# Two layer norms in a row computed as one, and the early score maxima of an attention stage reordered

## The chip, the cores and the metric

The kernel runs on one Trainium2 chip, on 8 cores at once, with the same program on each. The metric is the device time of the slowest core in microseconds (us). Engines are named as in the profile: PE is TensorE, DVE is VectorE, ACT is ScalarE, POOL is GpSimd, SP is SyncE. Every engine runs its own instructions strictly in order; what orders them against each other are semaphores written out by hand.

## What is computed

The input is x with two sequences of 2048 rows of 128 channels. The layers, each added to x:

```python
x = x + 0.5 * _L0_ffn_ref(_layernorm(x))     # 8 experts, 512 wide, silu(x@wg) * (x@wu) @ wd
x = x + _L0_attn_ref(_layernorm(x), ...)     # 16 heads of 8, within 4 groups of 512 rows
x = x + 0.5 * _L0_ffn_ref(_layernorm(x))
x = x + 0.5 * _L1_ffn_ref(_layernorm(x))     # 16 experts, top 2, "MoE" below
x = x + _L1_attn_ref(_layernorm(x), ...)     # 8 heads of 64 over all 2048 rows, one K and V for all heads
x = x + 0.5 * _L1_ffn_ref(_layernorm(x))
```

The entry of the second attention normalises twice: the model calls `_L1_attn_ref` on `_layernorm(x)`, and inside it the first step is again a layer norm, there with a weight and a bias:

```python
xn = layer_norm(x, norm_w, norm_b)           # x is already _layernorm(x)
q = xn @ Wq
kv = xn @ Wkv
sim = einsum('bhid,bjd->bhij', q, k)
attn = softmax(sim)
```

## The kernel before

Each core owns 512 rows (one group) of a sequence of four groups, and computes the layers up to the MoE for all four groups g = 0 to 3, since the second attention needs K and V of every row. From the second attention on it works for its own group 0 alone.

**One step stream.** `layer0_*` on each engine runs over steps n = 0 to 290. In step n an engine does its part of a FFN step (n below 256), of a score pair of the first attention, and of the MoE half-rounds that `moe_at[n]` lists. A MoE round r has two halves; round r belongs to group r // 8 and expert pair r % 8, and groups 0 to 3 are rounds 0 to 31. Rounds up to 20 are spread between the FFN steps, one half in one or two steps. From n = 268, round 21, a step holds one whole round and no FFN.

**What a round does on each engine.** PE: gate and up projections (3 matmuls each, since weights and activations are split into two float16 parts), the down projection of round r - 5 (3 matmuls), a broadcast of the scores (1). DVE: `UC`, `GB`, `MH` (L1019, L1028, L1034), reading PSUM. ACT: a silu and the high half `MHH` of MH (L962). POOL: the low half `MHL` (L999), which the down projection waits for.

**Closings.** The rounds behind a group's last one also carry that group's closing, at the round offsets of the table `CM`. For group g the offset counts from round 8(g + 1). Offsets 5 to 11 are: the expert sum leaves PSUM on ACT (`YTM`, L967), is transposed on PE (L332), is added to X on DVE (L340), then `norm_stats` (bn_stats L250, bn_aggr L254 on DVE), `norm_rstd` (L261, L264 on POOL), `norm_apply` (L275 on DVE), which leaves the normalised rows in `xn`. In step `apply` the DVE at once takes the statistics of `xn` again (second norm), POOL makes a second reciprocal root, and step `apply2` applies it. Then `tr`, `hi`, `lo`: PE transposes (L287), ACT applies weight and bias (`XA`, L295) and makes the float16 high part (`XTH`, L298), DVE makes the low part (`XTL`, L306). Step `k` projects K (PE, then `KA` on ACT L986, `KB` on DVE L1064), step `v` projects V (ACT L990, DVE L1069). All these products use one PSUM bank, `C_BANK`, in turn: `claim_c` makes PE wait for the last reader of the user before.

**Early maxima.** The attention stage needs, for each of its 8 heads, the row maxima of 16 score tiles (position = 4 * key chunk + query tile). For each, PE makes a 128x512 score tile in one of two PSUM banks (L1158) and DVE reduces it (L1166); PE may run two tiles ahead of DVE. They run in the order `m_index`. 24 of them, 12 of head 0 and 12 of head 1, are issued early, in rounds 35 to 41, behind the MoE part of that half-round, by the table `early_count`. The attention stage `att1_*` then makes the others in its own step stream: head u's tile is made 22 steps ahead of the step that uses its head, so head 1's positions 12 to 15 fall in steps 6 to 9 of head 0. In step 10 DVE takes the maximum of head 1 over its 16 tiles (L1350, L1353), PE turns it (L1215) and DVE puts it in a row of `QB` (L1356), before head 1 starts at step 16. In a step PE's maximum comes before the step's own scores S (L1228, L1229); ACT makes exp twice (L1291, L1296), and of every four steps POOL splits three and DVE one (L1337, L1342). In step 3 of a head, DVE also splits the query of a later head (L1146, L1147), behind ACT's `Q1` copy (L1141).

Of the kernel before, what the change touches and what calls it, by code (L numbers as in the profile page):

```python
# [33 lines left out]
NG = STRIDE  # L34
# [25 lines left out]
def program(nc, d):  # L60
    ctx = ExitStack()
    with ctx:
# [166 lines left out]
        def nf_round(p, g, rnd):  # L229

            return nf(p, g) if p < 4 else (2 * g + rnd if p == 4 else 2 * NG + g)

# [12 lines left out]
        def norm_stats(v, p, g, rnd=0):  # L245

            r = nf_round(p, g, rnd)
            for i in range(TG):
                src = chain(p).xn[:, i:i + 1, :] if rnd else X[:, ds(g * TG + i, 1), :]
# [6 lines left out]
        def norm_rstd(pool, p, g, rnd=0):  # L256

            r = nf_round(p, g, rnd)
            pool.wait_ge(chain(p).sem["agg"], (r + 1) * TG)
            carry_pool()  # L260
            nc.gpsimd.tensor_scalar(chain(p).ve[:, :], chain(p).mv[:, :, 1], EPS, None, ALU.add)\  # L261
# [5 lines left out]
        def norm_apply(v, p, g, rnd=0):  # L267

            r = nf_round(p, g, rnd)
            v.wait_ge(chain(p).sem["rstd"], r + 1)  # L270
            if not rnd and nf(p, g):
                v.wait_ge(chain(p).sem["xp"], nf(p, g))
            for i in range(TG):
                src = chain(p).xn[:, i:i + 1, :] if rnd else X[:, ds(g * TG + i, 1), :]
# [3 lines left out]
        def norm_xn_wait(v, p, g, rnd=0):  # L278
            v.wait_ge(chain(p).sem["xn"], (nf_round(p, g, rnd) + 1) * TG)

        def norm_transpose(pe, p, g, bank):

            norm_xn_wait(pe, p, g, 1 if p == 4 else 0)
# [568 lines left out]
        CM = dict(evac=5, turn=6, add=6, stats=6, apply=7, apply2=8, tr=9, hi=9, lo=9, k=10, v=11)  # L852
# [140 lines left out]
        def moe_pool(pool, s, r, half, span):  # L993
# [101 lines left out]
        early_m, taken = {}, 0  # L1095
        for at, count in early_count.items():
            early_m[at] = early_list[taken:taken + count]
            taken += count
# [70 lines left out]
        def att1_early_pe(pe, s, r, half):  # L1169
# [5 lines left out]
            for u, pos in early_m.get((r, half), ()):  # L1175
# [11 lines left out]
        def att1_early_dve(v, s, r, half):  # L1187
            if (r, half) in early_q:
                query_dve(v, s, early_q[r, half], C_BANK)
            for u, pos in early_m.get((r, half), ()):  # L1190
                maximum_dve(v, s, u, pos)
# [623 lines left out]
```

## Time and profile before

| | |
|---|---|
| median of 3 runs | 1133.61 us (1133.25 to 1154.28) |
| the profiled execution's own time | 1134.03 us |
| its span on the slowest core (core 1) | 1132.3 us |
| spans of the 8 cores | 1126.6 to 1132.3 us |
| PE, DVE, ACT, POOL busy | 86%, 75%, 58%, 57% of the span |
| mean granted TensorE clock, core 1 | 0.959 |

The profile is one execution, read on its slowest core. Busy shares are means over the stages; what a change is worth in a stage is read from that stage's own rows. The span is 1.7 us below the execution's own time; the difference lies outside the first and last instruction.

### The profile page before, as it was taken

To read this page: it belongs to the slowest core of one execution; us is meant where nothing else is said; L and a number is where in the kernel's file an instruction comes from. 1 tells how busy PE (TensorE), PEld (TensorE's weight loads), DVE (VectorE), ACT (ScalarE), POOL (GpSimd) and SP (SyncE) were. 2 spreads that over 40 slices of the span, in tenths; PEclk is the share of its full clock that TensorE was granted. 3 is DMA by queue.
4 is the path that set the end of the run, shared out by engine and by line. 5 is a ranking of instruction groups with operands and counts; after the bars stand their busy time and mean duration, and the time that the engine had idled before them with its cause. 6 is when DMAs were issued, how large, how long until landed. Compare 5 with 4: busy or idle time off the path is not lost. (4 is left out here: it accounts for less than half of the span.)

```text
span 1132.3 us, 17539 instructions; the slowest of 8 cores (1126.6 to 1132.3 us)
## 1 busy us (share of the span) xinstructions
PE 975.3 (86%) x6022; PEld 423.5 (37%) x6022; DVE 848.0 (75%) x1527; ACT 657.0 (58%) x1102; POOL 641.7 (57%) x672
## 2 busy tenths in 40 slices
PE   4899899999889988998899999999776588889846
PEld 1344333333333333333333444444332144555522
DVE  5879678777887788777874646756788779899746
ACT  4665546666566666665667555555442177677813
POOL 3778876555555555554633566667353166666833
PEclk9999999999999999999999999999987699999967
DMA  9300000000000000000000000000000000000000
GB/s 238 109 11 1 1 1 1 1 1 1 1 1 1 1 1 1 1 1 1 1 1 1 2 1 1 1 1 1 1 1 0 0 1 1 2 1 2 1 1 10
DMA packets 16074, 11.46 MB, mean 10 GB/s; under 512 B 4176, under 2 KB 13296, under 8 KB 15984
## 3 DMA queue, kind: packets, MB, share of 16 engines
q1 hardware_dynamic: 15984, 10.33, 3.4%
q8 instruction: 48, 0.79, 0.3%
q14 instruction: 42, 0.34, 0.1%
HBM read 10.06 MB, written 0.26 MB: 9 GB/s over the span
## 5 line engine op out<-in xcount | busy, mean ns | idle before, releaser
L666 POOL TENSOR_TENSOR HL<-H,HH 128x512 f16<-128x512 f32 x256 | 297.4, 1169 | 263.7 <-ACT HH L638 261.1
L638 ACT CAST HH<-H 128x512 f16<-128x512 f32 x256 | 158.0, 617 | 17.8 <-DVE H L709 17.6
L1602 DVE TENSOR_REDUCE MX<-PS 128x2 f32<-128x1024 f32 x128 | 156.0, 1218 | 9.2 <-PE PS L1441 9.2
L629 ACT ACTIVATE SG<-PS 128x512 f32<-128x512 f32 x127 | 75.9, 598 | 139.4 <-PE PS L314 139.0
L697 DVE SCALAR_TENSOR_TENSOR SG<-SG,PS 128x512 f32<-128x512 f32 x127 | 86.8, 683 | 88.7 <-ACT SG L629 88.5
L709 DVE SCALAR_TENSOR_TENSOR H<-SG,PS 128x512 f32<-128x512 f32 x129 | 87.6, 681 | 83.2 <-PE PS L314 50.1
L1318 POOL TENSOR_TENSOR PL<-P,PH 128x512 f16<-128x512 f32 x96 | 116.7, 1234 | 58.5 <-ACT PH L1296 55.2
L626 ACT ACTIVATE SG<-PS 128x512 f32<-128x512 f32 x129 | 77.0, 597 | 116.1 <-PE PS L314 115.7
L1529 ACT ACTIVATE P<-PS 128x1024 f32<-128x1024 f32 x128 | 130.5, 1020 | 1.5 <-PE PS L1435 1.2
L312 PE MATMUL PS<-XTH,WG 128*128 128x512 f16 x256 | 97.9, 382 | 6.5 <-POOL WD L526 4.3
L312 PE MATMUL PS<-XTH,WU 128*128 128x512 f16 x256 | 98.9, 386 | 4.5 <-DVE H L709 3.6
L312 PE MATMUL PS<-HH,WD 128*128 128x512 f16 x256 | 97.3, 380 | 5.6 <-POOL HL L666 5.5
L1291 ACT ACTIVATE P<-PS 128x512 f32<-128x512 f32 x128 | 76.8, 603 | 40.8 <-PE PS L1229 38.7
L313 PE MATMUL PS<-XTL,WG 128*128 128x512 f16 x256 | 98.0, 383 | 0.0
L313 PE MATMUL PS<-XTL,WU 128*128 128x512 f16 x256 | 97.8, 382 | 0.0
L314 PE MATMUL PS<-XTH,WU 128*128 128x512 f16 x256 | 97.8, 382 | 0.0
L314 PE MATMUL PS<-XTH,WG 128*128 128x512 f16 x256 | 97.8, 382 | 0.0
L313 PE MATMUL PS<-HL,WD 128*128 128x512 f16 x256 | 97.3, 380 | 0.0
L314 PE MATMUL PS<-HH,WD 128*128 128x512 f16 x256 | 97.1, 379 | 0.0
L713 DVE TENSOR_TENSOR H<-SG,PS 128x512 f32<-128x512 f32 x127 | 86.0, 677 | 6.7 <-PE PS L314 5.7
L1166 DVE TENSOR_REDUCE MX<-PS 128x1 f32<-128x512 f32 x128 | 84.5, 680 | 3.9 <-PE PS L1158 3.3
L1158 PE MATMUL PS<-KA,Q 128*128 128x512 f16 x128 | 51.9, 414 | 30.3 <-DVE MX L1166 27.1
(255 smaller groups left out, 2081.4 us busy)
## 6 DMA issues: line engine op xcount, KB each, us to landing
WST<-in_L_ffn_Wg SPq DMA_DIRECT2D x8, 256.0 KB, 5.4
WST<-in_L_ffn_Wu SPq DMA_DIRECT2D x8, 256.0 KB, 5.4
WST<-in_L_ffn_Wd SPq DMA_DIRECT2D x8, 256.0 KB, 7.0
X<-in_L_attn_x SPq DMA_DIRECT2D x4, 256.0 KB, 6.7
RMD<-in_L_ffn_down_proj SPq DMA_DIRECT2D x1, 512.0 KB, 9.1
RWQ<-in_L_attn_Wq SPq DMA_DIRECT2D x1, 256.0 KB, 4.0
RWO<-in_L_attn_Wo SPq DMA_DIRECT2D x1, 256.0 KB, 6.5
out<-X SPq DMA_DIRECT2D x1, 256.0 KB, 2.3
```

The source lines that it names most:

```text
L312: nc.tensor.matmul(out, w[0], x[0], start=start, stop=False, **kw)
L313: nc.tensor.matmul(out, w[0], x[1], start=False, stop=False, **kw)
L314: return nc.tensor.matmul(out, w[1], x[0], start=False, stop=stop, **kw)
L638: nc.scalar.copy(HH[:, m % 4, :], H32[:, m % 4, :]).then_inc(s["hi"], 1)
L666: nc.gpsimd.tensor_tensor(HL[:, m % 4, :], H32[:, m % 4, :], HH[:, m % 4, :], ALU.subtract).then_inc(s["h"], 1)
L697: nc.vector.scalar_tensor_tensor(out=SG[:, n % 2, :], in0=SG[:, n % 2, :], scalar=1.0, in1=PS[:, ffn_bank(n, 0), :], op0=ALU.add, op1=ALU. ...
L709: nc.vector.scalar_tensor_tensor(out=H32[:, n % 4, :], in0=SG[:, n % 2, :], scalar=2.0, in1=PS[:, ffn_bank(n, 1), :], op0=ALU.mult, op1=AL ...
L713: nc.vector.tensor_tensor(H32[:, n % 4, :], SG[:, n % 2, :], PS[:, ffn_bank(n, 1), :], ALU.mult).then_inc(s["prod"], 1)
L1166: nc.vector.reduce_max(MX1[:, u % 4, i * NG + kc:i * NG + kc + 1], PS[:, M_BANK + t % 2, :], AX.X)\
L1318: nc.gpsimd.tensor_tensor(PL[:, st % RP, :], P1[:, st % 4, :], PH[:, st % RP, :], ALU.subtract).then_inc(s["plp"], 1)
L1529: nc.scalar.activation(P32[:, slot:slot + 2, :], PS[:, S0_BANK:S0_BANK + 2, :], ACT.Exp, scale=float(D0) ** -0.5).then_inc(s["p32"], 1)
L1602: nc.vector.reduce_max(MX[:, mu % 2, first:first + TG + 1:TG], PS[:, M0_BANK:M0_BANK + 2, :], AX.X)\
```

## The change

The two norms become one. For var the variance of x, the reciprocal root of (1 + EPS) * var + EPS * EPS gives both norms at once, so for the attention's entry (p == 4) POOL's L261 multiplies by 1 + EPS and adds EPS squared; the same instruction form, with a factor of 1, serves the other norms. `norm_stats`, `norm_rstd` and `norm_apply` lose their second round, for all four groups, and the closing loses its step `apply2`: `tr`, `hi`, `lo`, `k` and `v` come one round earlier, and the rounds end at 42.

The early maxima become 18: the 12 of head 0 first, then 6 of head 1. Each entry of `early_at` gives the half-round in which PE issues them, the one in which DVE reduces them, and how many. They stand at other places, some behind a transpose or projection on PE and ahead of its last reader on DVE. Head 1's positions 6 to 11, six tiles, are left to the attention stage, where they fall in steps 0 to 5.

```diff
         def norm_rstd(pool, p, g):
...
+            once = (1.0, EPS) if p != 4 else (1.0 + EPS, EPS * EPS)
+            nc.gpsimd.tensor_scalar(chain(p).ve[:, :], chain(p).mv[:, :, 1], *once, ALU.mult, ALU.add)\
...
-        CM = dict(evac=5, turn=6, add=6, stats=6, apply=7, apply2=8, tr=9, hi=9, lo=9, k=10, v=11)
+        CM = dict(evac=5, turn=6, add=6, stats=6, apply=7, tr=8, hi=8, lo=8, k=9, v=10)
...
-            for rnd, what in enumerate(("stats", "apply")):
-                gi = moe_closing(r, span, what)
-                if gi is not None:
-                    norm_rstd(pool, 4, gi, rnd)
+            gi = moe_closing(r, span, "stats")
+            if gi is not None:
+                norm_rstd(pool, 4, gi)
...
             gi = moe_closing(r, span, "apply")
             if gi is not None:
                 norm_apply(v, 4, gi)
-                norm_xn_wait(v, 4, gi)
-                carry_v()
-                norm_stats(v, 4, gi, 1)
-            gi = moe_closing(r, span, "apply2")
-            if gi is not None:
-                norm_apply(v, 4, gi, 1)
...
-        early_list = [(u, kc * TG + i) for kc in range(NG - 2) for u in range(EARLY) for i in range(TG)]
-        early_list += [(u, (NG - 2) * TG + i) for u in range(EARLY) for i in range(TG)]
-        early_count = {(35, 0): 2, (35, 1): 4, (36, 0): 4, (36, 1): 6, (38, 1): 2, (39, 1): 2, (40, 1): 2, (41, 1): 2}
+        early_list = [(0, t) for t in range(USTEPS - TG)] + [(1, t) for t in range(6)]
+        early_at = [((35, 0), (35, 0), 2), ((35, 1), (35, 1), 1), ((36, 1), (36, 1), 3), ((37, 1), (37, 1), 2),
+                    ((38, 1), (39, 0), 2), ((40, 0), (40, 0), 2), ((40, 1), (40, 0), 2), ((41, 1), (41, 0), 2),
+                    ((42, 1), (42, 0), 1), ((42, 1), (42, 1), 1)]
```

## Rows read from the trace of the kernel before

**Rows 1.** Spans and mean granted clock, the slowest core and its die.

```profile
core 1: 1132.3 us, clock 0.959
...
die 0 (median of its cores): 1129.3 us, clock 0.960
```

**Rows 2.** The page's 40 slices of the span: PE busy and granted clock, in tenths.

```profile
PE   4899899999889988998899999999776588889846
...
PEclk9999999999999999999999999999987699999967
```

**Rows 3.** Core 1 by stretch: length, busy PE, PEld, DVE, ACT, POOL (x instructions), clock, DMA.

```profile
780.00:800.00 20.00, 18.86 (x92) 8.70 (x91) 11.20 (x19) 11.92 (x21) 11.50 (x11) 1.00 0.01 2
840.00:850.00 10.00, 9.60 (x56) 4.37 (x55) 8.44 (x14) 5.91 (x11) 3.47 (x3) 1.00 0.01 2
870.00:900.00 30.00, 17.26 (x66) 6.14 (x64) 23.00 (x58) 4.14 (x8) 4.00 (x7) 0.67 0.00 0
920.00:940.00 20.00, 17.35 (x174) 10.40 (x172) 18.42 (x31) 15.10 (x30) 14.10 (x12) 1.00 0.00 1
```

**Rows 4.** Timeline of ACT in step 255: start, length, instruction, tiles, [idle before].

```profile
796.03 0.78 ACT L295 ACTIVATE XA<-PS,NB,NW 128x512 f32<-128x512 f32 x1 [0.75 <-PE PS L287]
```

**Rows 5.** Timeline of DVE, group 1's closing, rounds 23 to 25.

```profile
827.10 1.94 DVE L275 TENSOR_SCALAR XNm<-X,MVm,RSm 128x128 f32<-128x128 f32 x4 [1.25 <-POOL RSm L264]
...
830.39 0.72 DVE L1019 TENSOR_SCALAR UC<-PS,BU 128x512 f32<-128x512 f32 x1
...
832.35 2.80 DVE L275 TENSOR_SCALAR XNm<-XNm,MVm,RSm 128x128 f32<-128x128 f32 x4
```

**Rows 6.** Timeline of DVE, group 2's closing, rounds 31 to 34.

```profile
857.18 1.95 DVE L275 TENSOR_SCALAR XNm<-X,MVm,RSm 128x128 f32<-128x128 f32 x4
...
862.44 2.80 DVE L275 TENSOR_SCALAR XNm<-XNm,MVm,RSm 128x128 f32<-128x128 f32 x4
...
869.25 0.94 DVE L1034 SCALAR_TENSOR_TENSOR MH<-UC,GB 128x512 f32<-128x512 f32 x1
```

**Rows 7.** Timeline of POOL beside rows 6: MHL twice, then the last of the four groups.

```profile
862.13 2.51 POOL L999 TENSOR_TENSOR MHL<-MH,MHH 128x512 f16<-128x512 f32 x2
...
871.42 1.15 POOL L999 TENSOR_TENSOR MHL<-MH,MHH 128x512 f16<-128x512 f32 x1 [1.77 <-ACT MHH L962]
```

**Rows 8.** Timeline of DVE, rounds 35 to 43 and the first step of the attention stage.

```profile
880.01 3.73 DVE L1166 TENSOR_REDUCE MX<-PS 128x1 f32<-128x512 f32 x6 [0.94 <-PE PS L1158]
883.66 0.68 DVE L340 TENSOR_TENSOR X<-X,PS 128x512 f32<-128x512 f32 x1
...
887.41 1.11 DVE L275 TENSOR_SCALAR XNm<-X,MVm,RSm 128x128 f32<-128x128 f32 x4 [0.45 <-POOL RSm L264]
...
891.59 1.12 DVE L275 TENSOR_SCALAR XNm<-XNm,MVm,RSm 128x128 f32<-128x128 f32 x4 [0.45 <-POOL RSm L264]
...
895.39 0.69 DVE L306 TENSOR_TENSOR XTL<-XA,XTH 128x512 f16<-128x512 f32 x1 [1.49 <-ACT XTH L298]
...
898.32 0.68 DVE L1064 TENSOR_TENSOR KB<-PS,KA 64x512 f16<-64x512 f32 x1 [1.04 <-ACT KA L986]
...
901.69 2.68 DVE L1166 TENSOR_REDUCE MX<-PS 128x1 f32<-128x512 f32 x4 [0.93 <-PE PS L1158]
```

**Rows 9.** Timeline of PE: the last down projection, then two K matmuls.

```profile
878.14 0.63 PE L312 MATMUL PS<-MHH,MD 128*128 128x512 f16 x1
...
896.61 0.63 PE L313 MATMUL PS<-XTL,WK 128*128 128x512 f16 x1
897.03 0.63 PE L314 MATMUL PS<-XTH,WK 128*128 128x512 f16 x1
```

**Rows 10.** Timeline of PE in round 27, two matmuls at the full clock.

```profile
840.42 0.38 PE L313 MATMUL PS<-XTL,MG 128*128 128x512 f16 x1
840.64 0.38 PE L314 MATMUL PS<-XTH,MG 128*128 128x512 f16 x1
```

**Rows 11.** Timeline of DVE, step 3 of head 0 in the attention stage.

```profile
912.36 0.99 DVE L1146 COPY QB<-Q 64x512 f16<-64x512 f16 x1 [6.18 <-ACT Q L1141]
```

More of the change, by code:

```diff
@@ L243, in carry_v, with norm_stats @@
             nc.vector.tensor_copy(SPARE[0][:, 0:1], SPARE[0][:, 1:2])
-        def norm_stats(v, p, g, rnd=0):
-            r = nf_round(p, g, rnd)
+        def norm_stats(v, p, g):
+            r = nf(p, g)
             for i in range(TG):
-                src = chain(p).xn[:, i:i + 1, :] if rnd else X[:, ds(g * TG + i, 1), :]
+                src = X[:, ds(g * TG + i, 1), :]
                 nc.vector.bn_stats(chain(p).bst[:, i, :], src).then_inc(chain(p).sem["stats"], 1)
@@ L254, in norm_stats, with norm_rstd @@
                 nc.vector.bn_aggr(chain(p).mv[:, i, :], chain(p).bst[:, i, :]).then_inc(chain(p).sem["agg"], 1)
-        def norm_rstd(pool, p, g, rnd=0):
-            r = nf_round(p, g, rnd)
+        def norm_rstd(pool, p, g):
+            r = nf(p, g)
             pool.wait_ge(chain(p).sem["agg"], (r + 1) * TG)
             carry_pool()
-            nc.gpsimd.tensor_scalar(chain(p).ve[:, :], chain(p).mv[:, :, 1], EPS, None, ALU.add)\
+            once = (1.0, EPS) if p != 4 else (1.0 + EPS, EPS * EPS)
+            nc.gpsimd.tensor_scalar(chain(p).ve[:, :], chain(p).mv[:, :, 1], *once, ALU.mult, ALU.add)\
                 .then_inc(chain(p).sem["var"], 1)
@@ L265, in norm_rstd, with norm_apply, norm_xn_wait @@
                 .then_inc(chain(p).sem["rstd"], 1)
-        def norm_apply(v, p, g, rnd=0):
-            r = nf_round(p, g, rnd)
+        def norm_apply(v, p, g):
+            r = nf(p, g)
             v.wait_ge(chain(p).sem["rstd"], r + 1)
-            if not rnd and nf(p, g):
+            if nf(p, g):
                 v.wait_ge(chain(p).sem["xp"], nf(p, g))
             for i in range(TG):
-                src = chain(p).xn[:, i:i + 1, :] if rnd else X[:, ds(g * TG + i, 1), :]
+                src = X[:, ds(g * TG + i, 1), :]
                 nc.vector.tensor_scalar(chain(p).xn[:, i:i + 1, :], src, chain(p).mv[:, i, 0:1], chain(p).rs[:, i:i + 1],
                                         ALU.subtract, ALU.mult).then_inc(chain(p).sem["xn"], 1)
-        def norm_xn_wait(v, p, g, rnd=0):
-            v.wait_ge(chain(p).sem["xn"], (nf_round(p, g, rnd) + 1) * TG)
+        def norm_xn_wait(v, p, g):
+            v.wait_ge(chain(p).sem["xn"], (nf(p, g) + 1) * TG)
         def norm_transpose(pe, p, g, bank):
-            norm_xn_wait(pe, p, g, 1 if p == 4 else 0)
+            norm_xn_wait(pe, p, g)
             if nf(p, g):
@@ L1089, in program @@
         early_q = {(28 + u, 1): u for u in range(EARLY)}
-        early_list = [(u, kc * TG + i) for kc in range(NG - 2) for u in range(EARLY) for i in range(TG)]
-        early_list += [(u, (NG - 2) * TG + i) for u in range(EARLY) for i in range(TG)]
-        early_count = {(35, 0): 2, (35, 1): 4, (36, 0): 4, (36, 1): 6, (38, 1): 2, (39, 1): 2, (40, 1): 2, (41, 1): 2}
-        early_m, taken = {}, 0
-        for at, count in early_count.items():
-            early_m[at] = early_list[taken:taken + count]
+        early_list = [(0, t) for t in range(USTEPS - TG)] + [(1, t) for t in range(6)]
+        early_at = [((35, 0), (35, 0), 2), ((35, 1), (35, 1), 1), ((36, 1), (36, 1), 3), ((37, 1), (37, 1), 2),
+                    ((38, 1), (39, 0), 2), ((40, 0), (40, 0), 2), ((40, 1), (40, 0), 2), ((41, 1), (41, 0), 2),
+                    ((42, 1), (42, 0), 1), ((42, 1), (42, 1), 1)]
+        early_pe, early_dve, taken = {}, {}, 0
+        for at_pe, at_dve, count in early_at:
+            some = early_list[taken:taken + count]
+            early_pe[at_pe] = early_pe.get(at_pe, []) + some
+            early_dve[at_dve] = early_dve.get(at_dve, []) + some
             taken += count
@@ L1174, in att1_early_pe @@
                 query_pe(pe, s, u, C_BANK)
-            for u, pos in early_m.get((r, half), ()):
+            for u, pos in early_pe.get((r, half), ()):
                 if m_index[u, pos] == 0:
@@ L1189, in att1_early_dve @@
                 query_dve(v, s, early_q[r, half], C_BANK)
-            for u, pos in early_m.get((r, half), ()):
+            for u, pos in early_dve.get((r, half), ()):
                 maximum_dve(v, s, u, pos)
```

2 lines of the change are left out of this document (removed).

## The prediction

> **What bounds the kernel now.** I read the spans first. The slowest core is core 1, 3.0 us above the median of its die [rows 1], so a gain on all cores shows in full, and a few us can come or go by which core is last. Next the 40 slices [rows 2]: PE is near 90% busy everywhere but in four slices of 28.3 us each, from about 792 to 906 us, where it shows 7, 7, 6, 5 and its clock falls to 6. That is the stretch the change edits. The windows [rows 3] say who is last where: from 780 to 800 us PE is 94% busy at clock 1.00, and group 0's closing lies in that stretch; from 840 to 850 PE is 96% and DVE 84% busy, side by side; from 870 to 900 us DVE has 23.0 of 30 us and PE 17.3 at a mean clock of 0.67; from 920 on, in the attention stage, DVE is 92% busy. The chain of waits alternates in the same way: PE up to 800, DVE, POOL and PE by turns to 870, then DVE's reductions and the norm chain. So an us of DVE time is worth an us after 870, nearly that in the closings of groups 1 and 2, and little before 800.
>
> **The change part by part.**
>
> *Group 0 and the seam to the rounds without FFN.* The norm work itself goes from a stretch that PE bounds: worth 0. But `tr` leaves the half-round in which the route product also holds `C_BANK`, and K takes its place. The last FFN step's HH waited on ACT behind XA, 0.78, from 796.03 on [rows 4], and XTH, about as long as a KA copy; behind KA alone it begins about 0.7 earlier. V's turn leaves round 19, where it delayed the FFN norm's apply by about 0.5. I take -1.2; the bounds are 0 (PE has its own backlog there) and -2.0.
>
> *Group 1.* Behind the first apply, which ends at 829.04, DVE spends until 830.39 on statistics, 1.35, and later 2.80 on the second apply [rows 5]: 4.15 gone. The transposes now follow the first apply in round 24, and XTL would wait about 0.5 more for them than UC, GB and MH (2.05 together) cover, K likewise. I take -3.5. Bounds: 0 if PE is the one that is late, -4.2 if all of it counts.
>
> *Group 2.* From the first apply's end at 859.13 to the end of the last MH of all rounds at 870.19 [rows 6] are 11.06 us. After: XTL starts 2.68 behind the apply (as from 892.71 to 895.39 [rows 8], all at the lower clock) and takes 0.69, so 3.4, in which UC, GB and MH fit; GB and MH 1.4; KB starts 2.24 behind XTL (896.08 to 898.32) and takes 0.68, another 1.5 behind those two; GB and MH 1.4. Sum 3.4 + 1.4 + 1.5 + 1.4 = 7.7. That is -3.3 (bounds -1 and -4.2). The second applies took 2.80 in both groups, but 1.12 where POOL was idle [rows 5, 6, 8]; two MHL lie beside the long one [rows 7]. The four applies cost 1.11 by the idle row, so by that row these two groups give only 2 x (1.35 + 1.12) = 4.9 against 8.3 by their own rows. I go by their own, since MHL will still run there. The Trainium skill, SBUF — State Buffer, section "SBUF: two separate sides", has it that VectorE and GpSimd share a port pair as an exclusive lock and the loser waits for the whole instruction. By that rule the wait is MHL's and could move to the next DVE instruction that needs the pair, the reads from PSUM not among them; the sum by it is the same -8.3 removed.
>
> *The maxima between the last MH and the add.* Before: 870.19 to the add at 883.66 is 13.5 us, with 16 reductions at 0.61 each, 9.8 [rows 8], and PE's last down projection, whose operand POOL had done at 872.57 [rows 7], issued only at 878.14 [rows 9] because it stood behind ten score tiles. After: 3 tiles ahead of it, 5 behind. From the last MH: MHH about 0.65 (1.23 lie between MH and MHL, with a KA copy that will be gone), MHL 1.15 [rows 7], down projection three starts of 0.42 and 0.2 more, which ends about 3.4 behind the MH; tile 3 is ready 0.6 later and reduced 0.6 later, 4.65; tiles 4 to 7 take 3.1 with PE's 0.6 between some of them, 7.25; the turn lies in that. So the add begins 7.25 behind the MH. V's 0.43, which lay among the reductions, and KB are then ahead and counted above. -6.2. Bounds: -4 (the turn's transposes of 1.0 come after the last tile instead of beside it, and a slower PE), -8.
>
> *Group 3's norm.* From the first apply at 887.41 to the second at 891.59 [rows 8] 4.18 go, all on the chain. But the early tiles now stand in its gaps ahead of the chain's own steps. Four reductions, 2.45, stand between the apply and XTL, whose wait is 2.6: +0.1. Two stand ahead of KB: K's third matmul starts at 897.03, one start is 0.42 behind the last [rows 9], so the tiles are ready at 898.1 and 898.5, both reduced at 899.35 where KB began at 898.32 [rows 8]: +1.0. One stands ahead of V's DVE part: +0.5. The last hides under PE's next tile. Net -2.6. Bounds: -4.2 and -1.
>
> *Head 0 of the attention stage.* The six tiles left over cost DVE 3.7. Before, DVE idled 6.18 ahead of step 3's query part [rows 11]: three fit there. The other three meet DVE working without a gap from 912.36 on, and PE's scores of steps 5 to 9 now stand behind a tile that waits for DVE (two banks). Their price is 1.8, and 0.4 for ACT's Q copy coming behind two more tiles on PE: +2.1. DVE is 92% busy from there [rows 3], so nothing takes it back. Bounds: +0.6 (one more finds a gap) and +3.7.
>
> POOL's L261 with two operations instead of one is the same short instruction on 4 columns: 0. No DMA and no SP or POOL queue entry is moved; POOL loses 1.5 for each group.
>
> Sum: -1.2 - 3.5 - 3.3 - 6.2 - 2.6 + 2.1 = -14.7. The profiled execution took 1134.0, its span 1132.3 and 1.7 around it; 1134.0 - 14.7 = 1119.3, and against the median, 0.4 lower, 1118.9. I say 1119.
>
> **The clock.** PE starts matmuls of 512 columns 0.42 apart where the clock reads 0.50 and 0.22 apart at 1.00 [rows 9, 10], which are 1.2 and 2.4 GHz. A round of 10 is 4.2 or 2.2. The change takes waits out of the rounds and puts fewer tiles into 870 to 885, so PE will idle there more. The Trainium skill, TensorE: Matmul & The Clock Gate, section "What's actually happening", says the slow clock is the default state and activity lifts it; that speaks against thinning PE's work, and the trace agrees in direction: mean 0.67 between 870 and 900.
>
> **The rivals.**
> *A. Only the tail counts.* PE, not DVE, is late in groups 1 and 2: PE is 96% busy from 840 to 850 [rows 3], and one round at the lower clock costs 2.0 more. Then the 6.8 of these groups and the 1.2 go but for about 1: -1 - 6.2 - 2.6 + 2.1 = -7.7, 1126. Against it: two MHL stand in a row behind POOL's second norm [rows 7], and PE's down projections wait for them; that goes.
> *B. Slower than before.* The clock stays at 1.2 GHz from round 24 through head 0's first 12 steps. Ten rounds carry eight times 10 matmuls at +2.0 where half were low before, +8; a step's PE work (3 x 512 columns and 776 of AV) is 0.96 or 1.93 against a step of 1.4, +0.5 each, +6.5, and the K, Q and V projections about +3. The gain of 14.7 is reached at about 15 us of such loss; with all, 1137. It decides once eight rounds and twelve steps both run low. Against it: the change adds six tiles to those steps, and the attention stage reached 1.00 within 5 us.
> *C. Head 0 takes more back.* All six reductions and a slower split beside POOL land on PE's scores: +5 for +2.1, 1122. The first step after the table load shows such a stall already, 6.18 of DVE's time [rows 11]. It lies inside the likeliest case's own range.
> *D. Over 2% faster.* More than 22.7 us needs every term at its favourable bound (2.0 + 4.2 + 4.2 + 8 + 4.2 - 0.6 = 22.0) and core 1's 3.0 to go too.
>
> **How the numbers follow.** Likeliest (with C) 0.74, 1112 to 1124; A 0.16, 1124 to 1130; B 0.04, of which over 2% slower 0.02; D 0.06. From 1111 to 1127 leaves out about 0.2: part of A, all of B, nearly all of D. Two per cent is 22.7 us, about what a measurement of this kernel can tell from no change. Faster by more: 0.06; slower by more: 0.02; within: 0.92.
>
> **What would show it.** After: no L275 on XN as its own input and 4 stats groups fewer; in round 25 no PE wait for MHL; last MH to add about 7 us; add to head 0's first scores about 20.0 where it was 22.6; head 1's first row of maxima about 2 later behind the first scores. It is wrong if the last down projection still waits on tiles, if rounds 24 to 34 keep their length, or if the clock between 840 and 860 drops well below 0.9.

## The result, and the profile after

The joined norm and the new order of the maxima make the kernel about 1% faster: the ratio of after to before is 0.9898, with a 95% interval of 0.9856 to 0.9941, which on 1133.6 us is 1122 us. The median of the four executions of after, 1132.72 us, lies above the range of the prediction, because in two of them (1142.6 and 1204.05) some of the cores ran at a lower granted clock than in the other two, which took 1121.0 and 1122.84; such executions, and in a profile the cores at such a clock, are left out of every comparison below.

The profiled execution took 1121.0 us against 1134.03 before. The page of after begins:

```profile
span 1119.0 us, 17470 instructions; the slowest of 8 cores (1114.5 to 1119.0 us)
...
PE   4899899999889989999899999989878588888936
...
PEclk9999999999999999999999999999988699999968
```

The four weak slices [rows 2] have become 8, 7, 8 and 5, and the clock there still falls to 6. The spans say how even the cores are:

```profile
core 6: 1119.0 us, clock 0.963
...
die 1 (median of its cores): 1118.4 us, clock 0.964
```

Core 1 stood 3.0 over its die before [rows 1]; core 6 stands 0.6 over its own. So of the 13.3 us that the longest span lost, 2.4 are of that kind, and the work of a typical core became about 10.9 shorter. The windows of core 6 (length, busy PE, PEld, DVE, ACT, POOL with counts, clock, DMA share, GB/s) answer to [rows 3], the third and fourth moved 10 and 8 us earlier as the work moved:

```profile
780.00:800.00 20.00, 19.38 (x94) 8.72 (x93) 10.03 (x16) 12.10 (x23) 10.42 (x10) 1.00 0.01 2
840.00:850.00 10.00, 9.39 (x45) 4.08 (x43) 8.88 (x16) 6.00 (x11) 3.48 (x3) 1.00 0.01 2
860.00:890.00 30.00, 19.01 (x76) 6.85 (x74) 22.91 (x48) 6.97 (x12) 6.12 (x7) 0.67 0.00 0
912.00:932.00 20.00, 16.41 (x164) 9.79 (x161) 18.51 (x31) 14.63 (x29) 14.62 (x12) 1.00 0.01 2
```

In the third, DVE is as busy as before, PE has 1.8 us more work in the same 30 us, and the clock is the same 0.67: the stretch is shorter, and of the same kind. The timeline of DVE on core 6 (start, length, instruction, tiles, count, idle before it and its releaser) answers to [rows 5, 6, 8, 11]:

```profile
828.77 2.80 DVE L273 TENSOR_SCALAR XNm<-X,MVm,RSm 128x128 f32<-128x128 f32 x4 [1.21 <-POOL RSm L262]
...
856.69 2.80 DVE L273 TENSOR_SCALAR XNm<-X,MVm,RSm 128x128 f32<-128x128 f32 x4
...
866.42 0.95 DVE L1031 SCALAR_TENSOR_TENSOR MH<-UC,GB 128x512 f32<-128x512 f32 x1
...
870.38 3.08 DVE L1160 TENSOR_REDUCE MX<-PS 128x1 f32<-128x512 f32 x5 [0.88 <-PE PS L1152]
873.37 0.68 DVE L338 TENSOR_TENSOR X<-X,PS 128x512 f32<-128x512 f32 x1
...
877.15 1.11 DVE L273 TENSOR_SCALAR XNm<-X,MVm,RSm 128x128 f32<-128x128 f32 x4 [0.49 <-POOL RSm L262]
...
881.12 0.68 DVE L304 TENSOR_TENSOR XTL<-XA,XTH 128x512 f16<-128x512 f32 x1
883.85 1.29 DVE L1160 TENSOR_REDUCE MX<-PS 128x1 f32<-128x512 f32 x2 [2.05 <-PE PS L1152]
885.05 0.67 DVE L1055 TENSOR_TENSOR KB<-PS,KA 64x512 f16<-64x512 f32 x1
887.07 0.69 DVE L1160 TENSOR_REDUCE MX<-PS 128x1 f32<-128x512 f32 x1 [1.34 <-PE PS L1152]
887.67 0.42 DVE L1060 TENSOR_TENSOR V<-PS,V 128x256 f16<-128x256 f32 x1
...
895.06 0.69 DVE L1160 TENSOR_REDUCE MX<-PS 128x1 f32<-128x512 f32 x1 [0.83 <-PE PS L1152]
897.54 0.69 DVE L1160 TENSOR_REDUCE MX<-PS 128x1 f32<-128x512 f32 x1 [1.79 <-PE PS L1152]
899.57 1.10 DVE L1140 COPY QB<-Q 64x512 f16<-64x512 f16 x1 [1.34 <-ACT Q L1135]
```

L273, L304, L1055, L1060 and L1160 of after are L275, L306, L1064, L1069 and L1166 of before. Three things are to be seen. The second apply is gone in all groups. The one that is left takes 2.80 in groups 1 and 2, where the first of two took 1.94 and 1.95 [rows 5, 6]. And ahead of KB and V stands a reduction that had itself waited for its score tile. POOL's timeline on core 6 shows what lies beside the 2.80:

```profile
828.71 2.27 POOL L997 TENSOR_TENSOR MHL<-MH,MHH 128x512 f16<-128x512 f32 x2
...
856.41 2.48 POOL L997 TENSOR_TENSOR MHL<-MH,MHH 128x512 f16<-128x512 f32 x2
```

And PE's timeline on core 6, its last down projection and one score matmul in the attention stage:

```profile
869.30 0.39 PE L310 MATMUL PS<-MHH,MD 128*128 128x512 f16 x1 [0.56 <-POOL MHL L997]
...
902.17 0.39 PE L1152 MATMUL PS<-KA,Q 128*128 128x512 f16 x1 [2.44 <-DVE MX L1160]
```

The first answers to [rows 7, 9]: the down projection now starts as its MHL is done, where it stood 5.6 behind it. The second row comes back below.

To compare kernels by stage, I read the same DVE instructions from the timeline of every core of the profiled execution and took the median over the cores (six of the eight in e3, e4 and e7). Each column runs from the point before it: to the start of group 0's first apply; to the add of group 1; to the add of group 2; to the end of the last MH; to the last add; to group 3's first apply; to XTL; to KB; to V; to the end of head 0's cast QB; to MR, the row of maxima, of head 1; to MR of head 2; to the end. Where there are two norms, the step from apply to XTL holds both.

```
        start  add1  add2  lastMH lastadd apply XTL   KB   V    QB   head1 head2 end
before  773.06 46.49 31.46 17.01  12.00   3.74  7.98  2.93 2.01 5.85 14.18 22.26 189.64
after   776.08 46.18 29.15 14.67   6.01   3.78  3.97  3.93 2.62 5.84 15.07 22.18 188.23
e1      774.25 46.30 29.03 14.67  10.17   3.78  3.80  2.93 2.01 5.85 15.03 21.86 189.87
e2      773.09 46.53 31.45 17.00   6.02   3.74  8.15  3.94 2.62 5.84 16.71 22.18 189.27
e3      773.29 46.19 29.21 14.67   6.02   3.77  3.97  3.93 2.62 5.84 15.14 22.18 189.44
e4      774.64 46.53 31.41 17.00  11.91   3.78  8.01  2.93 2.01 5.85 14.38 22.23 189.71
e5      775.15 46.11 29.63 13.35   7.74   3.77  3.97  3.93 2.62 5.84 16.05 22.22 189.67
e6      775.56 46.09 30.14 15.43   6.01   3.78  3.97  3.94 2.62 5.84 16.04 22.17 188.59
e7      774.60 46.26 29.10 14.68   6.01   3.78  3.97  2.92 2.01 5.85 16.75 22.17 188.42
e8      774.96 46.19 29.17 14.67   9.66   3.77  3.97  3.94 2.62 5.84 14.06 22.26 188.19
e9      773.19 46.27 29.14 14.67   6.01   3.77  3.97  2.92 1.91 5.74 14.17 22.27 189.57
e10     772.93 46.40 28.99 14.67   6.01   3.77  3.97  2.92 1.81 5.62 16.07 22.21 189.74
e11     774.68 45.87 28.59 14.15   6.01   3.77  3.97  3.94 2.62 5.84 17.15 22.61 190.18
e12     772.88 45.62 29.21 14.16   6.01   3.78  3.97  2.92 1.81 5.62 13.99 22.26 188.47
```

From before to after the edited stages give -0.3 - 2.3 - 2.3 - 6.0 - 4.0 + 1.0 + 0.6 + 0.9 = -12.4. Two stages that the prediction did not count moved too: the start by +3.0 and the last one by -1.4. Together -10.9 with the small rest.

The medians hide one thing that bears on the prediction, which was read from core 1 of before. From the last MH to the last add core 1 took 13.47, where its seven neighbours took 11.75 to 12.49.

### The profile page after: what moved, and what is told of

It reads as the page before. It is cut to its first block and busy times, and to the rows that moved or that the text cites. A ratio compares the mean times of both kernels' runs of the same rounds, so it can differ in the third digit from the quotient of the medians.

```text
span 1119.0 us, 17470 instructions; the slowest of 8 cores (1114.5 to 1119.0 us)
## 1 busy us (share of the span) xinstructions
PE 971.0 (87%) x6022; PEld 423.2 (38%) x6022; DVE 835.2 (75%) x1471; ACT 656.5 (59%) x1102; POOL 635.9 (57%) x660
## 5 line engine op out<-in xcount | busy, mean ns | idle before, releaser
L636 ACT CAST HH<-H 128x512 f16<-128x512 f32 x256 | 157.9, 617 | 19.9 <-DVE H L707 19.7
L1160 DVE TENSOR_REDUCE MX<-PS 128x1 f32<-128x512 f32 x128 | 84.9, 681 | 9.6 <-PE PS L1152 9.1
```

Of the source, the lines that this page charges most:

```text
L636: nc.scalar.copy(HH[:, m % 4, :], H32[:, m % 4, :]).then_inc(s["hi"], 1)
L1160: nc.vector.reduce_max(MX1[:, u % 4, i * NG + kc:i * NG + kc + 1], PS[:, M_BANK + t % 2, :], AX.X)\
```

## The experiments

**The two halves of the change.** e1 is after with the old list and places of the maxima; e2 is before, with both norms, and the new order of the maxima, those bound to the closing one round later as the closing itself is.

```
 e1 (on after)
+early_list = [(u, kc * TG + i) for kc in range(NG - 2) for u in range(EARLY) for i in range(TG)]
+early_list += [(u, (NG - 2) * TG + i) for u in range(EARLY) for i in range(TG)]
+early_at = [(at, at, k) for at, k in (((35, 0), 2), ((35, 1), 4), ((36, 0), 4), ((36, 1), 6), ((38, 1), 2),
+                                      ((39, 1), 2), ((40, 1), 2), ((41, 1), 2))]
 e2 (on before)
+early_list = [(0, t) for t in range(USTEPS - TG)] + [(1, t) for t in range(6)]
+early_at = [((35, 0), (35, 0), 2), ((35, 1), (35, 1), 1), ((36, 1), (36, 1), 3), ((37, 1), (37, 1), 2),
+            ((38, 1), (39, 0), 2), ((41, 0), (41, 0), 2), ((41, 1), (41, 0), 2), ((42, 1), (42, 0), 2),
+            ((43, 1), (43, 0), 1), ((43, 1), (43, 1), 1)]
```

> Only the joined norm, with the closings one round earlier; the 24 early maxima stand where they stood in the kernel before (16 of them between the last MH and the add, 2 behind the statistics and 2 in each later round). Theory (the terms add by stage, and only the stages that an edit touches move): add of group 1 to add of group 2 is 29.2 us as in the changed kernel (31.5 before), last MH to the last add stays about 11.5 to 12.0 (6.0 in the changed kernel), the last apply to XTL's start about 4.0, XTL to KB 2.9, head 0's first scores to head 1's row of maxima 14.2. Whole: about 6 us under the kernel before, 1128. Rival (the tail is one chain, so the tiles hide again once the second norm is gone): last MH to add falls under 9 and the whole comes within 2 us of the changed kernel, 1122.

> Only the new table of early maxima, with both norms kept and the tiles behind the transposes and projections one round later, with their closings. Theory: last MH to the last add about 6.5 (12.0 before, 6.0 in the changed kernel); stages of groups 1 and 2 as before (31.5 and 17.0); XTL to KB 3.9 and KB to V 2.6; head 0's scores to head 1's row 15.1; whole 3.5 to 4.5 us under the kernel before, 1129.5, and the start (first instruction to group 0's apply) 773, as before, since L261 keeps its form. Rival (most of the time in that stage is the chain MHH, MHL, down projection, turn, which the second norm in front delays): the stage stays above 9 and the whole is within 1.5 us of the kernel before.

Measured: e1 0.9918 (0.9900 to 0.9936), e2 0.9995 (0.9984 to 1.0006). The norm gives 0.8%, the new order alone nothing: of e2's 6.0 before the last add, 1.0 and 0.6 are lost ahead of KB and V and 2.5 in head 0. On top of e1 it gives 0.2% (after is 0.9898), but the two intervals overlap, so in whole times that isn't settled; the stage table shows -4.2 before the add against +1.6 ahead of KB and V. Both missed what was expected of them. e1 came out at a median of 1123.24, where 1128 was said: the norm alone also takes 1.8 out of the stage before the last add (10.17, where 11.5 to 12.0 was said). e2 came out at 1130.14 to 1133.68, where 1129.5 was said, with 16.71 in head 0 for 15.1; why is read below, from e7.

**POOL's instruction with two operations.** e3 is after with one operation in the norms that did not change; e4 is before with two in all of them, the first a multiplication by 1.

```
 e3 (on after)
+ops = (*once, ALU.mult, ALU.add) if p == 4 else (EPS, None, ALU.add)
+nc.gpsimd.tensor_scalar(chain(p).ve[:, :], chain(p).mv[:, :, 1], *ops) ...
 e4 (on before)
-nc.gpsimd.tensor_scalar(chain(p).ve[:, :], chain(p).mv[:, :, 1], EPS, None, ALU.add) ...
+nc.gpsimd.tensor_scalar(chain(p).ve[:, :], chain(p).mv[:, :, 1], 1.0, EPS, ALU.mult, ALU.add) ...
```

> The changed kernel, with L259 in its two-operation form only for the joined norm; the other norms add EPS with one operation as before. In the profile of the changed kernel the stage ahead of group 0's apply is 3.0 us longer (776.1 for 773.1), all of it by 65 us, where POOL's reciprocal root takes 1.55 for 1.04 and the DVE's apply beside it grows. Theory (a POOL instruction of another form starts about 0.1 us later and so falls together with other DVE instructions): the start comes back to 773 to 774, the whole is 2 to 3 us under the changed kernel, 1118.5. Rival (the start varies with the loading of the weights, from execution to execution): the start is anywhere from 773 to 777 and the whole equals the changed kernel's, 1121.

> The kernel before, with nothing changed but POOL's L261, which multiplies by 1.0 and adds EPS in one instruction for all norms (the numbers are the same). Theory (form of the instruction): the start becomes 776, and the whole is 2 to 3 us above the kernel before, 1136. Rival (variation of the loading): no difference, 1133.6, start 773 to 777 by chance.

Measured: e3 0.9890 (0.9869 to 0.9912), with 1119.22, 1119.33 and 1121.61 where after has 1121.0 and 1122.84, which whole times don't settle; e4 counts with one execution, 1136.37 beside 1132.18 to 1133.47 of before, and has no ratio. The start stage separates the kernels without overlap: 772.88 to 773.29 in the six with one operation (before, e2, e3, e9, e10, e12; mean 773.1), 774.25 to 776.08 in the eight with two (mean 775.0). So it costs 1.9 on the mean. Most of it arises in the first 66 us. Here is the first norm's last group before, POOL and DVE on core 0; the power is POOL's reciprocal root, WG, WU and HL are low halves of two weights and of an activation:

```profile
59.67 0.23 POOL L261 TENSOR_SCALAR VEf<-MVf 128x4 f32<-128x4 f32 x1
59.98 1.05 POOL L264 TENSOR_TENSOR RSf<-VEf,NHALF 128x4 f32<-128x4 f32 x1
```

```profile
60.04 0.68 DVE L526 TENSOR_TENSOR WG<-WST,WG 128x512 f16<-128x512 f32 x1
...
61.98 0.73 DVE L526 TENSOR_TENSOR WU<-WST,WU 128x512 f16<-128x512 f32 x1
```

And the same work of after, POOL and DVE on core 0:

```profile
61.96 0.19 POOL L259 TENSOR_SCALAR VEf<-MVf 128x4 f32<-128x4 f32 x1
62.23 1.55 POOL L262 TENSOR_TENSOR RSf<-VEf,NHALF 128x4 f32<-128x4 f32 x1
63.76 1.15 POOL L664 TENSOR_TENSOR HL<-H,HH 128x512 f16<-128x512 f32 x1
```

```profile
62.22 0.69 DVE L524 TENSOR_TENSOR WG<-WST,WG 128x512 f16<-128x512 f32 x1
...
64.16 1.30 DVE L524 TENSOR_TENSOR WU<-WST,WU 128x512 f16<-128x512 f32 x1
```

The instruction itself is not longer (0.19 for 0.23). But the power behind it begins 0.01 after DVE's WG, where it began 0.06 ahead of it, and takes 1.55 for 1.05; POOL's HL comes 0.5 later and overlaps WU, which takes 1.30 for 0.73. In e3 the power is ahead of WG again, and its row reads:

```profile
61.08 1.05 POOL L263 TENSOR_TENSOR RSf<-VEf,NHALF 128x4 f32<-128x4 f32 x1
```

The same pair of lengths, 1.04 and 1.54, stands at 42 us before and 44 us after. It is so on every core compared: the powers at 42 and 60 us take 1.04 or 1.05 in the kernels with one operation and 1.54 to 1.56 in those with two. (At 24 us it is the other way, 1.53 and 1.42.) The Trainium skill, SBUF — State Buffer, section "SBUF: two separate sides", says VectorE and GpSimd take turns at a shared port pair, and the loser waits for the other's whole instruction; by that rule the order of two starts decides who waits. These rows agree from one side: the power waits where WG is first, and HL and WU meet as it says, but WG keeps its 0.68 where the power is first. In this group the power starts 0.98 behind the start of DVE's aggregate where it started 0.91; why the two-operation form brings these 0.07, no run shows.

The two waits are only part of it. The starts of these two powers lie 17.6 us apart on all 46 cores compared with one operation. With two they lie 18.2 apart on 16 of 60 cores, and 19.9 on the other 44; another 0.6 follows behind the last power. On exactly these 44 the granted clock falls to 0.50 for 3.4 us, at 50 to 53 us, and on none of the 46. Windows of core 5 before, where it stays, and of core 3 after, where it falls:

```profile
49.00:52.00 3.00, 2.82 (x15) 1.55 (x16) 1.90 (x5) 2.29 (x5) 2.35 (x3) 1.00 0.04 0
```

```profile
49.00:52.00 3.00, 2.36 (x9) 1.19 (x10) 1.73 (x3) 1.69 (x4) 2.71 (x3) 0.71 0.04 0
```

So the form costs about 1.2 on every core, and 1.7 more where the clock falls. That it is PE's longer wait behind the late norm that lets the clock fall is argued from these rows; no run isolates it.

**Was it the earlier round or the work saved?** e5 gives the closing its old rounds back, with one norm, and has the maxima bound to it one round later.

```
-CM = dict(evac=5, turn=6, add=6, stats=6, apply=7, tr=8, hi=8, lo=8, k=9, v=10)
+CM = dict(evac=5, turn=6, add=6, stats=6, apply=7, tr=9, hi=9, lo=9, k=10, v=11)
```

> The changed kernel with the joined norm, but with the closings in the rounds where they stood: transposes, K and V of a group one round later again (and the tiles behind them with them). It tells apart what the saved DVE and POOL work is worth in groups 1 and 2 and what the earlier round is. Add of group 1 to add of group 2 was 31.5 us before and 29.2 in the changed kernel; add of group 2 to the last MH 17.0 and 14.7. Theory (the work is what counts; the earlier round only moves the wait for the transposes and projections): 29.2 and 14.2 to 15, group 0's apply to group 1's add 46.5. Rival (the earlier round is what shortens the stages, since it takes the transposes away from the route product's bank): 31 and 16.5.

Measured: 0.9911 (0.9890 to 0.9932). From the add of group 2 to the last add it takes 13.35 + 7.74 = 21.1, after 14.67 + 6.01 = 20.7; group 1 is 0.5 longer. The saved DVE work gives nearly all; the shift is worth at most 0.5 in a group.

**Why groups 1 and 2 gave 2.3 each and not 3.5 and 3.3.** Theory: MHL, which stood behind POOL's second norm, now lies beside the only apply and takes it from 1.94 to 2.80. e6 holds the two MHL back until the apply is through. e11 moves, beside that, the transposes of XN ahead of the down projection on PE.

```
 e6 (on after), in moe_pool ahead of MHL
+gi = moe_closing(r - 1, span, "stats")
+if gi in (1, 2):
+    norm_xn_wait(pool, 4, gi)
 e11 (on e6), in moe_pe: this block stands ahead of the down projection, not behind turn_y
+gi = moe_closing(r, span, "tr")
+if gi is not None:
+    norm_in_c(pe, 4, gi)
```

> The changed kernel, in which POOL makes the MHL after a joined norm's root only when the apply of groups 1 and 2 is done. In the changed kernel that apply takes 2.80 us for 1.94 before, with two MHL beside it, and 1.11 in group 3, where POOL is idle. Theory (the apply waits for POOL's instructions at a shared resource; with them held back it takes its own time): the four applies take 1.1 in groups 1 and 2; POOL's MHL come 1.2 later, which the down projections of those rounds can bear; the stages get shorter by 1 to 1.7 us each (29.2 to 28, 14.7 to 13.5), the whole 1118.5. Rival (the length of the apply is its own, or the MHL that is held back is late for PE): the applies stay at 2.8, or the stages keep their length because PE waits for the MHL in their place; whole 1121.

> The changed kernel with POOL's MHL held until the apply of groups 1 and 2 is done, and besides with the closing's transposes ahead of the down projection in PE's order. With the hold alone the applies took 1.11 for 2.80, but add of group 1 to add of group 2 was 30.1 for 29.2 and add of group 2 to the last MH 15.4 for 14.7: PE's transposes stand behind a down projection that waits for the MHL. Theory (the chain of a closing is apply or MHL, whichever ends later, since both stand ahead of the transposes): with the transposes freed, XTL of group 2 starts 7.5 us behind the add (9.5 in the changed kernel), and the stages come to 28.5 and 13.3. Rival (DVE and PE have enough other work in these rounds that the closing's chain does not set the pace): XTL earlier, but the stages within 0.4 of 30.1 and 15.4, as MHL's lateness delays the rounds themselves.

Measured: e6 0.9928 (0.9905 to 0.9951), e11 0.9911 (0.9887 to 0.9935); neither beats after in whole time. e6 on core 0, DVE, then PE:

```profile
855.69 1.11 DVE L273 TENSOR_SCALAR XNm<-X,MVm,RSm 128x128 f32<-128x128 f32 x4
```

```profile
858.18 0.61 PE L310 MATMUL PS<-MHH,MD 128*128 128x512 f16 x1 [5.39 <-POOL MHL L1000]
...
859.87 1.06 PE L285 MATMUL PS<-ID,XNm 128*128 128x128 f32 x4
```

The apply takes 1.11, so the cause of the 2.80 is shown. Yet the groups became longer, 30.14 and 15.43 against 29.15 and 14.67: XN is ready at 856.80, and PE turns it only at 859.87, because the transposes stand behind a down projection that waits for the MHL now held back. In e11, on core 0:

```profile
854.29 1.09 PE L285 MATMUL PS<-ID,XNm 128*128 128x128 f32 x4 [4.11 <-issue]
855.57 0.61 PE L310 MATMUL PS<-MHH,MD 128*128 128x512 f16 x1 [0.20 <-POOL MHL L1000]
```

The transposes start as XN is there, and the groups take 28.59 and 14.15, where 28.5 and 13.3 was expected. That is only 0.5 to 0.6 below after, though the apply is 1.7 shorter. The wait has moved once more. This is the MH behind the apply, in e11 on core 0 and then in after on core 6:

```profile
855.62 1.56 DVE L1034 SCALAR_TENSOR_TENSOR MH<-UC,GB 128x512 f32<-128x512 f32 x1 [0.18 <-POOL MHL L1000]
```

```profile
860.78 0.69 DVE L1031 SCALAR_TENSOR_TENSOR MH<-UC,GB 128x512 f32<-128x512 f32 x1
```

The MHL that was held back now lies beside MH, in both groups and on every core of e6, e11 and e12 (1.55 or 1.56, and 0.17 of waiting). So of the 1.7 that the apply wins, MH gives back 1.0, and it ends only 0.7 earlier behind the apply's start. A second bound stands beside it: PE needs the two MHL as well, as its wait of 5.39 in e6 shows.

**The price of a maximum.** e8 puts six more tiles between the last MH and the last add.

```
+early_list = [(0, t) for t in range(8)] + [(1, t) for t in range(6, 12)] + [(0, t) for t in range(8, 12)]
+early_list += [(1, t) for t in range(6)]
 early_at: ((36, 1), (36, 1), 3) -> 6, ((37, 1), (37, 1), 2) -> 5
```

> The changed kernel with the six tiles of head 1 that it left to the attention stage made early again, between the last down projection and the add (14 tiles there for 8). Theory (in the closing a tile costs its reduction, 0.5 to 0.6 us; in head 0's first steps, where DVE waits for ACT, six tiles cost 0.9 together): last MH to add 9.2 to 9.7 (6.0), head 0's scores to head 1's row of maxima 14.2 (15.07), whole 2.5 us above the changed kernel. Rival (the two places cost the same): both stages move by the same 0.9 to 2.1 and the whole does not change.

Measured: 0.9915 (0.9894 to 0.9936). The stage grows from 6.01 to 9.66, 0.61 a tile, and head 0 gives back 15.07 - 14.06 = 1.0. DVE, core 0:

```profile
868.41 7.22 DVE L1161 TENSOR_REDUCE MX<-PS 128x1 f32<-128x512 f32 x11 [0.89 <-PE PS L1153]
```

Eleven in a row with hardly a gap. So the price is DVE's whole reduction, and 3.65 us spent there return 1.0 in head 0.

**KB and V wait for a tile that waits for PE.** e7 puts PE's scores ahead of its K and V products instead of behind them; e10 is e7 with e3's single operation.

```
 e7 (on after)
-((41, 1), (41, 0), 2), ((42, 1), (42, 0), 1), ((42, 1), (42, 1), 1)]
+((41, 0), (41, 0), 2), ((42, 0), (42, 0), 2)]
```

> The changed kernel with its last four early tiles moved ahead on PE: two issued ahead of the K product (while PE waits for XTL) and reduced behind XTL, two issued ahead of the V product and reduced behind KB, in place of tiles behind the products whose reductions stand ahead of KB and of V's part. Theory (the tiles cost 1.0 and 0.6 only because they are ready too late): XTL to KB goes from 3.9 back to 2.9, KB to V from 2.6 to 2.0, everything else as in the changed kernel; whole 1.6 us under it, 1119.5. Rival (PE then issues the K product later, as a tile waits for a bank that DVE frees only behind XTL): XTL to KB stays at 3.5 or more.

> The changed kernel with its last four early tiles in the gaps and one-operation norms for the others, without the further tile. Theory: start 773.2 as in the other kernels with one operation (773.1, 773.1, 773.3, against 774.3 to 776.1 in five with two), gap stages 2.9 and 2.0; the head 0 stage 15.1 on a core whose clock stays up and 16.1 to 17.1 on one whose clock falls. Whole 1118.5. Rival (the start's length has nothing to do with the instruction's form): start above 774.

Measured: e7 0.9885 (0.9864 to 0.9906), e10 0.9884 (0.9860 to 0.9907). Both stages return to 2.92 and at most 2.01, as expected. Core 2 of e7, DVE:

```profile
878.06 0.68 DVE L304 TENSOR_TENSOR XTL<-XA,XTH 128x512 f16<-128x512 f32 x1
878.66 1.28 DVE L1160 TENSOR_REDUCE MX<-PS 128x1 f32<-128x512 f32 x2
880.98 0.68 DVE L1055 TENSOR_TENSOR KB<-PS,KA 64x512 f16<-64x512 f32 x1 [1.04 <-ACT KA L984]
```

The reductions are done before ACT's KA, and DVE waits for the chain, no longer the chain for DVE. But head 0 takes the 1.6 back, all of it in e7 and 1.0 in e10: 16.75 and 16.07 for 15.07. Its windows on core 2:

```profile
891.70:894.70 3.00, 3.00 (x9) 0.96 (x7) 0.69 (x1) 2.58 (x6) 2.21 (x2) 0.60 0.00 0
894.70:897.70 3.00, 0.77 (x3) 0.11 (x2) 2.25 (x3) 2.15 (x5) 1.98 (x3) 0.97 0.00 0
897.70:900.70 3.00, 2.95 (x14) 1.54 (x15) 2.80 (x5) 1.09 (x2) 0.66 (x2) 0.50 0.01 3
```

The granted clock reaches 0.97 of 2.4 GHz, and after a stretch with 0.77 us of PE work it is back at 1.2 GHz for 3 us. PE's row there:

```profile
897.75 0.61 PE L1152 MATMUL PS<-KA,Q 128*128 128x512 f16 x1 [2.20 <-DVE MX L1160]
```

Its counterpart on core 6 of after is the row at 902.17 above. The waits are alike: a tile of head 1 stands on DVE behind QB's copy, which waits for ACT's Q. After the wait the matmul takes 0.61 in the one and 0.39 in the other, so its length alone does not decide. What goes with it is the moment at which the clock had risen, read from the granted clock of every core compared and counted from the end of head 0's cast QB. On 60 cores PE waits 2.20 to 2.48 at this place:

| clock rose behind QB's cast | cores | fell after | stage head1 |
|---|---|---|---|
| 2.2 to 3.2 us | 18 | all | 15.8 to 16.2 |
| 3.4 to 4.3 us | 17 (all 8 of after) | none | 15.1 to 15.2 |
| 4.6 to 5.4 us | 25 | all | 16.6 to 17.2 |

So after kept its clock here by the luck of its timing: e3, whose program is the same in this stretch, has the fall on two of its six cores. The fall shows in the medians of e2, e5, e6, e7, e10 and e11 as 1.0 to 2.1 us over after's 15.07.

**Taking that tile away.** e9 is e10 with tile 11 of head 1 done early, so that step 5 has none.

```
+early_list = [(0, t) for t in range(USTEPS - TG)] + [(1, t) for t in (*range(6), 11)]
+early_at: ... ((42, 0), (42, 0), 2), ((42, 1), (42, 1), 1)]
```

> The changed kernel with one-operation norms for the others, its last four early tiles in the gaps of PE ahead of the products, and one tile more made early: head 1's position 11, which fell in step 5 of head 0, is issued behind the V product and reduced behind V's part, where DVE idles 0.9. In the run with the tiles in the gaps alone, head 0's scores to head 1's row took 16.75 us for 15.07, and the granted clock, after rising, fell back to 0.50 about 9 to 12 us behind the first scores on every core. Theory (PE waits in steps 4 to 6 for tiles that wait for DVE, the clock falls in that wait, and this costs the 1.7): with one tile less there PE waits about 0.6 less, the clock falls on fewer cores, and the stage takes 14.8 on those and about 16.1 on the others; the gap stages stay at 2.9 and 2.0. Whole 1117.5. Rival (the clock's fall depends only on when the first scores come): all cores fall and the stage stays at 16.5 or more; whole 1119.

Measured: 0.9865 (0.9846 to 0.9884), 1116.64 to 1118.99. The windows of core 4:

```profile
891.70:894.70 3.00, 2.32 (x16) 0.86 (x15) 1.28 (x2) 3.00 (x8) 2.69 (x3) 1.00 0.00 0
894.70:897.70 3.00, 1.86 (x19) 1.02 (x17) 2.94 (x5) 1.95 (x5) 2.51 (x2) 1.00 0.01 3
897.70:900.70 3.00, 2.61 (x32) 1.70 (x31) 3.00 (x7) 2.06 (x5) 1.18 (x2) 1.00 0.00 0
```

And PE's longest wait for a maximum there:

```profile
896.03 0.39 PE L1153 MATMUL PS<-KA,Q 128*128 128x512 f16 x1 [1.14 <-DVE MX L1161]
```

The clock stays up on seven of the eight cores, and the stage takes 14.17, as before the change. One tile of 0.61 changed it by 16.07 - 14.17 = 1.9. On four of these cores the clock had risen 2.6 to 2.9 behind QB's cast; with the longer wait, all 18 cores whose clock had risen by 3.2 had the fall. So here it is the shorter wait that counts. Without a fall the stage takes 15.07 with the tile and 13.99 without it; so about 1.1 of the 1.9 is the tile and its wait, and the rest the clock. The Trainium skill, TensorE: Matmul & The Clock Gate, section "What's actually happening", says the slow clock is the default and PE's activity lifts it. By that rule a stall just after the rise can undo it; the traces agree in direction: 43 of the 60 cores with the long wait had the fall, and one of the 13 of e9 and e12 with a wait of 1.13 or 1.14.

**All together.** e12 is e9 with e6's hold and e11's transposes, which had won 0.5 to 0.6 in each of groups 1 and 2 but lost in head 0.

> Everything that made a stage shorter, together: the changed kernel with one-operation norms for the others, tiles in the gaps, head 1's position 11 made early, POOL's MHL held until the apply of groups 1 and 2 is done and the transposes ahead of the down projection. Theory (stages are separate chains, so the terms add, as long as the clock stays up in head 0's first steps): start 773.2, add of group 1 to add of group 2 28.6, to the last MH 14.15, last MH to add 6.0, XTL to KB 2.9, KB to V 2.0, head 0's stage 14.2; whole 1.0 us under the run with the further tile alone, 1116.7. Rival (the stages end in other phases of the clock, and head 0's stage takes 16 or more again on most cores): whole 1118 to 1119.

Its profiled execution took 1115.17 us and another 1115.78, beside 1132.67 to 1133.74 of before. So 1.6% stands on two executions, and there is no ratio. The spans of its cores are 1109.3 to 1113.1 us. Its median core took 1111.05, 17.9 below before's 1128.9, and head 0's stage is 13.99. Groups 0 and 2 are 0.6 and 0.5 shorter than in after, group 1 no shorter (29.21, where 28.6 was expected), and why stays open.

## Why the prediction was right or wrong

**What held.** The stretch and the order of the gains held: norm 0.8% by itself, maxima next. *The maxima between the last MH and the add*: -6.2 predicted, -6.0 measured, and the stage is 6.02 also under two norms (e2); 0.61 a tile held for e8's six. But that the two numbers agree is luck: the 13.5 that the term started from is core 1's and not the 12.0 of a typical core, and the 7.25 that it ended at came as 6.01. The sum reckoned the down projection's starts at 0.42, the lower clock, and its matmuls took 0.39, the higher one; the fourth tile's reduction began 3.0 behind the MH (867.37 to 870.38) where 4.0 was reckoned. *Group 3's norm*: -2.6 predicted; -4.0 + 1.0 + 0.6 = -2.4 measured, with KB's +1.0 to the tenth. *Head 0*: +2.1 predicted, +0.9 measured in after, where the clock stays up; where it falls the same tiles make the stage up to 17.15 (e11). Three tiles lie in the old idle of 6.18 [rows 11], of which 0.83, 1.79 and 1.34 are left, as forecast; the other three cost 0.9 where 2.2 was taken. The signs by which it should be judged came: no apply on XN as its own input; PE's wait of 1.51 for MHL at 833.50 gone; last MH to add 6.0 where about 7 was said; and add to the first scores 3.78 + 3.97 + 3.93 + 2.62 + 5.84 = 20.1 where 20.0 was said. The clock from 840 to 860 read 0.91 on core 6, where it had read 0.98 on core 1 before.

**The term that failed most is "POOL's L261 with two operations instead of one is the same short instruction on 4 columns: 0".** The instruction is short, and the term was still +1.9 on the mean of eight kernels and +3.0 in the profile of after. The step read a duration where it should have read an order: the form moved the start of the power by 0.07, past a DVE instruction that had started 0.06 behind it (e3 and the start stage show it). That costs 1.2 on every core, and a fall of the clock at 50 us adds 1.7 on most. And the diff changes L261 for every norm; the loss lies in one that is otherwise untouched.

**Groups 1 and 2: -3.5 and -3.3 predicted, -2.3 and -2.3 measured.** The sums left the first apply at 1.94 and took all of the second's 2.80 away. The step "the sum by it is the same -8.3 removed" failed: in after the apply that is left takes 2.80. In the sentence before, the prediction had itself drawn from the Trainium skill, SBUF — State Buffer, section "SBUF: two separate sides", that the wait is MHL's and could move to the next DVE instruction that needs the pair. It did: the remaining apply took it, e6 shows it (1.11 with MHL held back), and there MH took it in turn (1.55 for 0.69). The sum did not follow. What is removed in a group is then 1.35 + 1.94 = 3.3 and not 4.15, so 0.86 of the 1.1 that is missing on the mean is this. The rest wasn't separated.

**Group 0 and the seam: -1.2 predicted, -0.3 measured.** The bound of 0 was named, for PE's own backlog, and PE is 97% busy from 780 to 800 in after. The later closing rounds give at most 0.5 in a group (e5).

**The last stage, 0 predicted, -1.4 measured.** It lies behind all edits. It is 187.4 to 190.2 on single cores of kernels that don't differ there, so the medians of one profile carry no verdict, and why it varies stays open.

**The rivals.** A (only the tail counts, 1126) fell: groups 1 and 2 gave 4.6 in after and 4.8 in e1, where 1 was said. B, slower by the clock, did not decide, but its mechanism is in the runs on a small scale: a fall back to 0.50 behind its first rise costs 1 to 2 us in the medians of six of the kernels. C named 1122, and after took 1121.0 and 1122.84, but not for its reason: head 0 took back less than forecast, while start and groups 1 and 2 took 3.0 and 2.2. D did not come; e12, with five more edits, comes to 1.6%.

On the slowest core the errors partly cancel: -10.9 on a typical core is 3.8 short of -14.7, and the slowest core's 3.0 over its die, which the prediction called a few us either way, shrank to 0.6.

## What to carry to other kernels

Where two engines take turns at a resource, removing an instruction that waited does not remove its wait: price the one that is left by the longest row beside it, and hold the other engine back once to learn what lies underneath; here the wait moved on to the next instruction. A change of form on a short helper instruction shows up in every place that calls it, and near a tie of two starts 0.07 us decided 0.5 us each time, and a clock fall behind it more than that; keep the old form where nothing new is needed. Filler work belongs on its engine ahead of the work whose wait it is to fill, and a stage just behind a clock rise is no cheap place to leave work that can stall PE.

## What was not expected of the hardware

- A TENSOR_SCALAR of 128x4 on POOL with two operations is not longer in the rows (0.19 for 0.23), yet the chain from the aggregate to the power grew by 0.07, and such shifts moved the point at 773 us by 1.2 to 3.0 us.
- The same power of 128x4 on POOL takes 1.05 where it starts ahead of DVE's WG and 1.55 where it starts 0.01 behind it.
- The apply of four instructions takes 1.11 where POOL is idle or held, 1.94 beside one MHL and 2.80 beside two.
- Taking the wait of the port away (2.80 to 1.11) shortened the groups by 0.6 at most, since MH then took 1.56 for 0.69, and lengthened them by 0.8 to 1.0 where PE's order stayed.
- A wait of PE of 2.20 us behind the clock's rise was followed by matmuls of 0.61 us in e7, one of 2.44 in after by matmuls of 0.39; over 60 cores the moment of the rise told the two apart, and not the length of the wait.
- A change of one short POOL instruction went with a fall of the clock at 50 us on 44 of 60 cores, where none of 46 had one.
